# Stores and later loads in one queue of SyncE, the load of a freed place behind the next store

## The edit

The stores move from ScalarE's program to SyncE's. There, store n is followed by the load of half n + 8, into the place from which store n - 1 reads; the load still waits until that store has landed. The number of places stays nine, and nothing else differs.

```diff
+    LAG = 1
...
+            def store(b, h):
+                cs = HC // PIECES[b]
+                for i in range(PIECES[b]):
+                    sp.wait_ge(y_added, (b * C + h * HC + (i + 1) * cs) // 2)
+                    sp.dma_start(half_in_dram(y, b, h, i * cs, (i + 1) * cs),
+                                 chunks(b, h * HC + i * cs, cs)).then_inc(stored[(b * XH + h) % HALVES], 16)
+
...
-            for n in range(HALVES, NB * XH):
-                load_x(n // XH, n % XH)
+            for n in range(NB * XH):
+                store(n // XH, n % XH)
+                later = n - LAG + HALVES
+                if n >= LAG and later < NB * XH:
+                    load_x(later // XH, later % XH)
...
         @block.scalar
         def _(act):
-            def store(b, h):
-                cs = HC // PIECES[b]
-                for i in range(PIECES[b]):
-                    act.wait_ge(y_added, (b * C + h * HC + (i + 1) * cs) // 2)
-                    act.dma_start(half_in_dram(y, b, h, i * cs, (i + 1) * cs),
-                                 chunks(b, h * HC + i * cs, cs)).then_inc(stored[(b * XH + h) % HALVES], 16)
-
...
             for b in range(1, NB):
                 quarters(b)
                 x_rows(b)
-                store(b - 1, 0)
                 exponentials(b)
-                store(b - 1, 1)
                 copy_m(b)
-            store(LAST, 0)
-            store(LAST, 1)
```

## What the kernel has to compute

```python
t = einsum('bnr,bor->bno', einsum('bni,bri->bnr', x, B[ids]), A[ids])
base = t @ W_org.T
coeffs = softmax((t.mean(axis=1) @ Wq.T) @ keys.T / sqrt(128))       # 8 experts
delta = einsum('be,bser,ero->bso', coeffs, einsum('bsi,eir->bser', t, down), up)
y = x + base + delta
```

## The kernel as it stood

| | before |
|---|---|
| time, median of 3 runs | 230.08 us (229.82 to 230.14) |
| profiled execution, its own time | 229.79 us |
| its span in the profile | 228.0 us |
| bytes moved | 95.65 MB, 61.95 read and 33.55 written |
| busy: TensorE / VectorE / ScalarE | 206.6 / 85.0 / 24.7 us |
| waits of SyncE for a store, ahead of a load | 76.2 us, 7 times |

### One profiled run, no edit

How to read it: one execution, slowest core, us unless ns; L and a number is a source line. 1 busy time by engine, 2 the same in 40 slices (tenths; PEclk the granted TensorE clock), 3 DMA queues, 4 the chain that set the end, 5 groups by cost and what they waited for, 6 DMA issues and landing times.

```text
span 228.0 us, 2487 instructions
## 1 busy us (share of the span) xinstructions
PE 206.6 (91%) x1088; PEld 74.0 (32%) x1088; DVE 85.0 (37%) x106; ACT 24.7 (11%) x62; POOL 3.0 (1%) x12
## 2 busy tenths in 40 slices
PE   7699999999999999999999999999599998987900
PEld 3255556343444333323232232332122322222200
DVE  2000010000010000249498494975841866654910
ACT  2000010001100000222130211302101300111000
POOL 0000040000000000000000000000000000000000
PEclk9979999999999999999999999999859999799555
DMA  6999999999999999999999999999999999999995
GB/s 245 428 429 436 418 441 420 428 434 423 431 434 417 434 428 423 431 428 420 434 434 417 443 427 423 437 420 437 431 420 436 428 428 437 417 437 431 425 443 230
DMA packets 6922, 95.65 MB, mean 420 GB/s; under 512 B 768, under 2 KB 768, under 8 KB 768
## 3 DMA queue, kind: packets, MB, share of 16 engines
q1 hardware_dynamic: 4608, 61.95, 64.1%
q10 hardware_dynamic: 2304, 33.56, 34.5%
HBM read 61.95 MB, written 33.55 MB: 419 GB/s over the span
## 4 chain that ended last, share of the span: by engine, by line
PE 63%; DMA 21%; DVE 11%; ACT 1%; issue 0%; SPq 0%
PE y_ps L218 25%; DVE xs L463 10%; PE bx_ps L255 9%; DMA out_y<-xs 9%; PE m_ps L286 8%; DMA xs<-in_x 8%; PE y_ps L301 8%; PE y_ps L210 7%; DMA xs<-in_w_gq 3%; PE m_ps L277 2%; PE y_ps L211 2%; PE bx_ps L262 1%; PE y_ps L239 1%; ACT m_sb L413 1%; DVE g_scaled L453 0%
## 5 line engine op out<-in xcount | busy, mean ns | idle before, releaser
L463 DVE TENSOR_TENSOR xs<-y_ps,xs 128x1024 f32<-128x1024 f32 x64 | 75.1, 1219 | 40.7 <-PE y_ps L301 40.5
L218 PE MATMUL y_ps<-xs,head_sb 128*128 128x512 f32 x128 | 57.5, 598 | 0.0
L301 PE MATMUL y_ps<-xr,m_sb 16*128 16x512 f32 x256 | 45.8, 678 | 2.4 <-ACT m_sb L413 1.4
L255 PE MATMUL bx_ps<-xs,b_sb 128*32 128x512 f32 x256 | 34.2, 637 | 2.5 <-DMA xs<-in_x 2.5
L218 PEld LDWEIGHTS y_ps<-xs,head_sb 128*128 128x128 f32 x128 | 23.5, 190 | 30.9 <-issue 30.9
L286 PE MATMUL m_ps<-up_sb,g_scaled 128*16 128x512 f32 x256 | 30.2, 604 | 0.2 <-DVE g_scaled L453 0.2
L301 PEld LDWEIGHTS y_ps<-xr,m_sb 16*128 16x128 f32 x256 | 14.6, 192 | 28.9 <-DVE xs L463 12.6
L210 PE MATMUL y_ps<-xs,head_sb 128*128 128x512 f32 x32 | 18.0, 646 | 2.1 <-DMA xs<-in_w_gq 2.1
L255 PEld LDWEIGHTS bx_ps<-xs,b_sb 128*32 128x32 f32 x256 | 6.9, 113 | 25.3 <-issue 25.3
L286 PEld LDWEIGHTS m_ps<-up_sb,g_scaled 128*16 128x16 f32 x256 | 7.1, 99 | 22.4 <-issue 21.2
L490 DVE COPY p_sb<-y_ps 128x512 f32<-128x512 f32 x2 | 1.4, 691 | 30.1 <-PE y_ps L218 30.1
(11 more groups left out here) (34 smaller groups left out, 41.6 us busy)
## 6 DMA issues: line engine op xcount, KB each, us to landing
xs<-in_x SPq DMA_DIRECT2D x16, 2048.0 KB, 20.2
out_y<-xs ACTq DMA_DIRECT2D x16, 2048.0 KB, 21.0
xs<-in_w_main SPq DMA_DIRECT2D x8, 2048.0 KB, 20.0
xs<-in_w_gq SPq DMA_DIRECT2D x4, 1280.0 KB, 11.7
up_sb<-in_up SPq DMA_DIRECT2D x2, 2048.0 KB, 23.0
head_sb<-in_head SPq DMA_DIRECT2D x1, 1104.5 KB, 5.1
xs<-in_b_tab SPq DMA_DIRECT2D x1, 1024.0 KB, 26.2
```

The lines of the kernel that those rows point to most:

```text
L218: mm = nc.tensor.matmul(y_ps[:, j * S:(j + 1) * S], a_sb[:, n, :], w_ring[:, at, j * S:(j + 1) * S], start=(n == 0), stop=(n == C - 1))
L255: mm = nc.tensor.matmul(bx_ps[at:at + TILE, :], b_sb[:, b, c * R:c * R + TILE], chunks(b, c), start=(c < 4), stop=(c >= C - 4))
L301: mm = nc.tensor.matmul(y_ps[:, bank * S:(bank + 1) * S], m_sb[rows, b % 2, i * P:(i + 1) * P], xr[rows, b % 2, :], start=True, stop=True)
L463: nc.vector.tensor_tensor(at, y_ps[:, pair:pair + 2 * S], at, ALU.add).then_inc(y_added, 1)
```

## Forecast, written ahead of the run

The prediction took the DMA to bound the kernel. It summed 0 for bytes, 0 for waits and perhaps -0.3 to +0.5 us at the seams, and forecast 230.0 us, range 229.0 to 231.8.

## Timing with the edit

About level: a run takes 0.18% more time than it did.

| | before | after |
|---|---|---|
| time, median | 230.03 us (229.73 to 230.64, 22 runs) | 230.45 us (229.75 to 230.97, 22 runs) |
| ratio, 95% interval | | 1.0018 (1.0012 to 1.0024) |
| profiled execution, its own time | 229.79 us | 230.47 us |
| its span | 228.0 us | 228.6 us |

The kernel became slower by 0.42 us: little, but more than the measurement is uncertain. The ratio is estimated from the single runs and is not the quotient of the two medians.

The account below looks back on a forecast made before the run.

Parts of the forecast that it names:

- The DMA bounds the kernel, and the bytes do not change: Whole kernel: DMA engines at nine tenths or more after the first slice, except the last; 95.65 MB, 223 us at some 429 GB/s.
- The queue does not run dry while SyncE waits for a store: At SyncE's waits: store n stands queued while store n-1 lands; a batch's PE work about 14 us against 19.6 us of transfers.
- The rival: At one or two of seven waits the queue runs dry about 2 us each; 233 us; slower side given 0.25.
- The last load comes earlier, near 188 us, and the arithmetic gains a little slack: Kernel end: eight stores, about 39 us of traffic, behind the last load; it lands near 188 us, not near 195.
- One queue was enough before: Up to 105 us, loads alone ran at the same 428 GB/s in one queue.
- 0 for the bytes: Whole kernel: the change moves no byte, so this term adds 0 us.
- the seams: Term added to 0 for bytes and 0 for waits: perhaps -0.3 to +0.5 us; place not further specified.
- the 0.2% that was called likeliest: Whole kernel's time: within 0.2% of before, given 0.55, against 0.20 for faster and 0.25 for slower.

## Looking back

### Why the prediction was wrong

The main cause first. With stores and loads in one queue the kernel took 230.45 us against 230.03 (ratio 1.0018, interval 1.0012 to 1.0024), and 230.52 against 230.09 when it was run again. With the stores put back into ScalarE's queue, and the loads still let go at the same points, it took 230.13 against 230.09 (1.0000, 0.9991 to 1.0009). So putting the stores into the loads' queue costs 0.4 us, and the new order of the loads does not. In both profiles of the single queue the engines lose time in one place: from 120 to 135 us they moved 418 GB/s, against 430 before and 433 with two queues, at an unchanged DMA share of 1.01. That is (430 - 418) / 430 x 15 = 0.42 us; packets of 16 KB took longer there, by 0.50 and 0.48 us in sum for each engine, against 0.07 before and with two queues.

- *The DMA bounds the kernel, and the bytes do not change.* Right. 95.65 MB both times, nine tenths or more in every slice between the first and the last.
- *The queue does not run dry while SyncE waits for a store.* Right. SyncE waited 56.2 us for stores and 51.7 us for additions, and the busy share of the DMA fell nowhere. The rival, a ready store held up behind a blocked load until the queue is empty (233 us), did not come. One split of the stores over both queues did empty it: with only stores 0 to 3 in SyncE's queue the kernel took 237.7 us, and in its profiled execution (241.04 us) the last load landed 11 us late.
- *The last load comes earlier, near 188 us, and the arithmetic gains a little slack.* Right. It landed at 189.1 us instead of 193.0 (the 195 was the start of the products that need it, not its landing), and the last store was issued at 214.9 instead of 217.6. It bought nothing, since the transfers behind it were the limit.
- *One queue was enough before: loads alone ran at 428 GB/s; so 0 for the bytes and -0.3 to +0.5 us at the seams, 230.0 us.* Here it failed. The rate of loads alone was taken for the rate of loads and stores in turn. The term for the seams had no measurement behind it and was given a middle near 0, and it measured +0.42 us. That lies within the term's own bounds and within the 0.2% that was called likeliest, so what failed is the middle of the term, and with it the direction: the forecast of an unmoved time does not hold against an interval that starts at 1.0012.

What goes with the loss, the packets show. 41 packets of 16 KB took over 0.68 us where 18 did before; 16 and 14 of them, in the two profiles, belong to the first load that follows stores in the one queue, and they alone make some 0.4 us of delay for each of the 16 engines. The engines ended 0.65 and 0.54 us later on average than before; with two queues and the loads let go as in the changed kernel it was 0.16 us. A stream of 80 loads and 80 stores without arithmetic showed that it is not a price for each switch: one queue took 787.49 us, two took 786.24, only 1.25 us for 71 loads in turn with stores, and after 161 us just one long packet was left. By then the engines had drifted 4.5 us apart, nearly the 4.9 us of a transfer, so that some read while others wrote. That the drift is what ends it is not shown: no run changed the drift alone, and in the kernel the long packets became few with the engines only 2.5 and 3.1 us apart, while in the stream they went on at 3.5 us and more.

The Trainium skill, "DMA: Bandwidth & Descriptors", section "Rules for kernel authors", says that spreading transfers over issuing engines does not help bandwidth, since all run on the same 16 engines. In the streams' steady stretch the trace agrees: 431 GB/s in one queue and in two. In the kernel there is a difference of 0.2%, and the measurement decides. The Trainium skill, in the section "Queues, rings and completion order" of the same page, says that an engine takes packets from its queues in turn. The trace agrees: before, from 109 to 116 us, the packets of the stores' queue and of the loads' queue alternate one by one on each of the 16 engines, but for three places. With stores in both queues, one of ScalarE's queue landed ahead of one that SyncE had issued 8 us earlier.

What stays open: why the packets get long at the first switch; how much of the 0.42 us is their delay and how much the spread of the engines at the end; and what part the later issue of stores 4 to 7 has, which came with the one queue (by up to 12 us). With stores 0 to 3 in ScalarE's queue and the rest in SyncE's, a dip appeared while both queues were still in use (423 GB/s), the profiled execution took 230.08 us all the same, and the ratio, 1.0012 (1.0000 to 1.0023), fits nearly all readings. And with the stores back in ScalarE's queue and the loads let go as in the changed kernel, the profiled execution took 230.36 us without a dip, nearly the 230.47 of the changed kernel's: its last engine ended 1.6 us behind the average of the 16, where before it was 1.2. That the single queue costs is shown by the times; that its cost is the dip is argued from two profiles with it against two without, and these two executions do not fit it.

### What to carry to other kernels

Where the DMA was full from end to end, a new order of the same bytes gained nothing and lost 0.42 us at its seams. Where nothing measured stands behind a term like this, say which way it leans before calling it zero. Read share and GB/s together: here a share of 1.01 with fewer GB/s was slow packets, and in the kernel of 237.7 us a share of 0.75 and 0.66 was an empty queue. Slack that the change gave to the arithmetic ahead of a full DMA was worth nothing. Stores that free places for loads want care when they are split over two queues: with the early ones in the loads' queue and the late ones in the other, it cost 3.2%; the other way round the ratio was 1.0012 (1.0000 to 1.0023).

### What the runs showed of the hardware

- From 120 to 135 us the same kernel's transfers ran at 418 GB/s (one queue) and at 430 and 433 (two queues) with the DMA share at 1.01 each time; in the one queue single packets of 16 KB took up to 1.4 and 1.6 us there instead of 0.611. It is no property of one queue alone: two queues had such packets where stores first met loads in the stream (10 to 13 us, up to 1.5 us), and once in the kernel.
- In the streams the 16 DMA engines drifted apart and stayed apart while the queues were full: in one queue they ended 5.1 us apart, in two 2.3 us. The last engine sets the time: each of five profiled executions of the kernel took 2.7 to 2.9 us more than the end of its last engine.
- Beside each fetch of instructions a packet on the same engine took 1.0 to 1.2 us, in every kernel with arithmetic, instead of 0.611.
